# Adding a token's two one-hot rows on VectorE before the rank product of a mixture-of-experts router

**Trace summary.** How to read it: one execution, slowest core, us unless ns; L and a number is a source line. 1 busy time by engine, 2 the same in 40 slices (tenths; PEclk the granted TensorE clock), 3 DMA queues, 4 the chain that set the end, 5 groups by cost and what they waited for, 6 DMA issues and landing times.

```text
span 377.0 us, 8724 instructions
## 1 busy us (share of the span) xinstructions
PE 367.0 (97%) x2688; PEld 337.0 (89%) x2689; DVE 266.6 (71%) x771; ACT 224.4 (60%) x466; POOL 225.4 (60%) x253
## 2 busy tenths in 40 slices
PE   8899999999999999999899999999999999999994
PEld 8789888898988889898778999999999999888884
DVE  4678697978979788876686965565565555347995
ACT  3683966839385693936555466766766766432230
POOL 3101515667667666755777656776676767719672
PEclk9999999999999999999999999999999999999998
DMA  8997991450716235673669679855655675769994
GB/s 260 393 296 212 290 394 75 158 210 28 294 45 265 98 140 224 248 287 101 242 198 329 207 250 288 268 169 180 185 164 178 207 231 201 281 237 417 414 391 172
DMA packets 44561, 86.93 MB, mean 231 GB/s; under 512 B 6633, under 2 KB 31342, under 8 KB 42736
## 3 DMA queue, kind: packets, MB, share of 16 engines
q1 hardware_dynamic: 36720, 68.28, 53.2%
q0 software_dynamic: 6864, 16.93, 11.9%
q10 hardware_dynamic: 944, 1.32, 1.1%
HBM read 48.19 MB, written 42.40 MB: 240 GB/s over the span
## 4 chain that ended last, share of the span: by engine, by line
PE 89%; DVE 6%; ACT 1%; issue 1%; DMA 1%; DVEq 0%; SPq 0%
PE bank L1286 72%; PE bank L1515 4%; PE bank L1293 3%; PE bank L1403 3%; PE bank L1541 2%; DMA x<-in_L_attn_x 1%; PE bank L1333 1%; PE bank L1335 1%; PE bank L1343 1%; DVE res_early L1246 1%; DVE cxT_lo L885 1%; DVE res_early L1105 1%; DVE res_late L1246 0%; PE bank L1355 0%; DVE pT_lo L885 0%
## 5 line engine op out<-in xcount | busy, mean ns | idle before, releaser
L642 POOL DMA_INDIRECT y_by_token<-cy,dest x79 | 77.8, 985 | 34.1 <-issue 18.7
L600 POOL DMA_INDIRECT rows_by_expert<-xn,slot x64 | 62.7, 980 | 22.9 <-issue 19.8
L679 ACT ACTIVATE xn<-x,shift,rstd 128x256 f32 (+1 forms) x58 | 30.2, 591 | 38.1 <-POOL shift L583 38.1
L1286 PE MATMUL bank<-we_hi,cxT_hi 128*128 (+1 forms) x158 | 46.2, 292 | 0.3 <-DVE cxT_lo L885 0.3
L1286 PE MATMUL bank<-we_hi,cxT_lo 128*128 (+1 forms) x158 | 44.5, 281 | 0.0
L1286 PE MATMUL bank<-we_lo,cxT_hi 128*128 (+1 forms) x158 | 44.4, 281 | 0.0
L1286 PE MATMUL bank<-v_hi,pT_hi 128*128 128x256 f32 x128 | 36.9, 288 | 0.0
L1286 PE MATMUL bank<-v_lo,pT_hi 128*128 128x256 f32 x128 | 36.2, 283 | 0.0
L1286 PE MATMUL bank<-v_hi,pT_lo 128*128 128x256 f32 x128 | 36.1, 282 | 0.0
L575 POOL TENSOR_SCALAR var_eps<-mean_var 128x4 f32<-128x4 f32 x14 | 3.2, 228 | 53.0 <-DVE mean_var L907 52.7
L885 DVE TENSOR_TENSOR chT_lo<-bank,chT_hi 128x512 fp32r<-128x512 f32 (+1 forms) x20 | 13.7, 684 | 27.9 <-ACT chT_hi L663 27.9
(11 more groups left out here) (244 smaller groups left out, 1201.5 us busy)
## 6 DMA issues: line engine op xcount, KB each, us to landing
cx<-rows_by_expert SPq DMA_DIRECT2D x80, 130.0 KB
y<-y_by_token SPq DMA_DIRECT2D x16, 512.0 KB, 10.9
we_hi_dram<-we_hi_part SPq DMA_DIRECT2D x7, 768.0 KB, 4.8
x_dram<-x SPq DMA_DIRECT2D x8, 512.0 KB, 2.8
x<-in_L_attn_x SPq DMA_DIRECT2D x7, 512.0 KB, 7.4
x2T_dram<-x2T_a SPq DMA_DIRECT2D x3, 1024.0 KB
we_hi<-we_hi_dram SPq DMA_DIRECT2D x1, 3072.0 KB, 10.9
rows_by_expert<-pads SPq DMA_DIRECT2D x1, 2080.0 KB
```

Of the source, the lines that this page charges most:

```text
L600: g.indirect_dma_start(rows_by_expert, bass.IndirectOffsetOnAxis(ap=slot[par][:, c:c + 1], axis=0), xn2[par][:, c % NT, :], None).then_inc ...
L642: g.indirect_dma_start(y_by_token, bass.IndirectOffsetOnAxis(ap=dest[m][:, s:s + 1], axis=0), cy[m % 2][:, s, :], None, bounds_check=2 * T ...
L679: last = a.activation(dst[:, j, 0:D], src, ACT.Identity, bias=shift[k][:, j:j + 1], scale=rstd[k][:, j:j + 1])
L1286: last = t_.matmul(dst, l, r, start=(n == 0), stop=(n == 3 * len(terms) - 1))
```

**Starting point.**

| | before |
|---|---|
| median of three runs | 379.1 us (378.7 to 379.35) |
| the profiled execution | 378.77 us, span 377.0 us |
| granted TensorE clock | 0.997 |
| TensorE busy | 367.0 us (97%), 2688 matmuls |
| VectorE busy | 266.6 us (71%), 771 instructions |
| ScalarE busy | 224.4 us (60%) |
| GpSimd busy | 225.4 us (60%) |
| chain that ended last | TensorE 89%, VectorE 6%, others 1% or less each |

**Computes.**

```python
# x: [8, 512, 256]
x = x + attention(layernorm(x))                  # q k^T, softmax, times v, for each batch
xf = layernorm(x).reshape(4096, 256)
shared = silu(xf @ Sg) * (xf @ Su) @ Sd
probs = softmax(xf @ Wr)                         # [4096, 16]
topk_p, topk_i = top_k(probs, 2)
cw = zeros(4096, 16); cw[t, topk_i[t]] += topk_p[t]
routed = sum over e of (silu(xf @ Wg[e]) * (xf @ Wu[e]) @ Wd[e]) * cw[:, e]
return x + routed + shared
```

**Modification.** VectorE writes the one-hot rows as before, and then adds the two choices into a new tile `chosen` ([128, 64], bf16). The addition waits for the comparison by a semaphore of its own (`rt_hot_k`), and TensorE now waits for the addition. `rank` runs its products over `chosen`, once: one with `before` and four with `ones`, five a batch. `onehot` stays, since the choice of rows in `route_b` still reads it.

```diff
+        chosen = sb("chosen", [P, NT * E], BF16)
...
-                                 ALU.is_equal).then_inc(S["rt_hot"], 1)
+                                 ALU.is_equal).then_inc(S["rt_hot_k"], 1)
+                dve.wait_ge(S["rt_hot_k"], i + 1)
+                v_.tensor_tensor(chosen[:, :], onehot[:, 0, :], onehot[:, 1, :], ALU.add).then_inc(S["rt_hot"], 1)
...
                 pe.wait_ge(S["rt_hot"], i + 1)
-                for k in range(K):
-                    t_.matmul(bank[at][:, 0:NT * E], before[:, :], onehot[:, k, :], start=(k == 0), stop=False,
-                              skip_group_check=True)
-                for k in range(K):
-                    for j in range(NT):
-                        last = t_.matmul(bank[at][:, (j + 1) * E:(NT + 1) * E].rearrange("p (c e) -> p c e", e=E),
-                                         ones[:, :],
-                                         onehot[:, k, j * E:(j + 1) * E].unsqueeze(1).to_broadcast([P, NT - j, E]),
-                                         start=False, stop=(k == K - 1 and j == NT - 1), skip_group_check=True)
+                t_.matmul(bank[at][:, 0:NT * E], before[:, :], chosen[:, :], start=True, stop=False, skip_group_check=True)
+                for j in range(NT):
+                    last = t_.matmul(bank[at][:, (j + 1) * E:(NT + 1) * E].rearrange("p (c e) -> p c e", e=E), ones[:, :],
+                                     chosen[:, j * E:(j + 1) * E].unsqueeze(1).to_broadcast([P, NT - j, E]),
+                                     start=False, stop=(j == NT - 1), skip_group_check=True)
                 last.then_inc(S["rank_done"], 1)
```

More of the change, by code:

```diff
@@ L271, in block_kernel @@
             x1_out x2T_out
-            logitsT_done logitT_read logits_done logit_read rt_top rt_pick rt_hot rt_over rt_exp rt_sum
+            logitsT_done logitT_read logits_done logit_read rt_top rt_pick rt_hot_k rt_hot rt_over rt_exp rt_sum
             rank_done rank_read rt_row rt_rowpick rt_slot rt_best row_end
```

**After the run.** Slower: a run takes 2.1% more time than it did.

The changed kernel takes 386.98 us (median of six runs, 386.31 to 387.7) against 378.81 us (378.67 to 379.35): ratio 1.0213, with a 95% interval of 1.0202 to 1.0225. It is 8.2 us slower; the forecast was 378.6 us, about the time before.

The account below looks back on a forecast made before the run. TensorE was taken to set the pace, except where it waits on VectorE in batches 6 and 7. Savings of 0.84 us less 0.5 us for additions gave about -0.35 us; leaning a little lower, 378.6 us, range 377.9 to 379.5 us.

Parts of the forecast that it names:

- six batches with 0.14 us less on TensorE: Rank products of batches 0 to 5: five instead of ten save TensorE 0.14 us a batch, -0.84 us in all.
- two additions of 0.25 us on the path: VectorE's additions in batches 6 and 7, where TensorE waits on VectorE's chain: +0.25 us each, about +0.5 us.
- there batch 6 gains nothing and pays 0.25 us: After the last attention batch TensorE waits for xn behind VectorE's residual: no gain from shorter products, addition costs 0.25 us.
- In batches 0 to 5 the addition is free: VectorE's addition costs nothing in batches 0 to 5: TensorE reaches the rank product some four microseconds after the comparison.
- The sizes of the operations: Estimates at the rank product: VectorE's addition 0.25 us a batch, five TensorE products about 0.14 us instead of 0.28 us.
- The addition of the last batch: Batch 7's routing, from VectorE's comparison to the subtractions TensorE awaits: pays 0.25 us, and the shorter product gains nothing.
- The rival that was named, a fixed cost of changing products: Ten products' 0.28 us is mostly switching cost, which five pay too; only two additions remain: 379.6 us; no separate chance.

**Why the prediction was wrong.**

The forecast was 378.6 us, from 379.1 us: six batches with 0.14 us less on TensorE, and two additions of 0.25 us on the path. The kernel took 387.0 us.

**The step that failed is the price of batch 6, "there batch 6 gains nothing and pays 0.25 us".** It took the addition of the last attention batch for a delay of its own length. The main cause of the 8.2 us is something that no term of the sum contained: GpSimd blocks an operation of VectorE. VectorE's scaling of the softmax sums (128 x 4 numbers) starts at 188.57 us instead of 188.12 us: its batch came 0.23 us later out of the batches ahead, and its own addition brought 0.22 us. There GpSimd's subtraction of 128 x 1536, recorded from 189.06 to 192.58 us, blocks it: the scaling takes 4.04 us instead of 0.16 us. The last batch's normalised rows, on which TensorE waits, come 4.1 us later; TensorE has 0.30 us of work in 4 us and then runs in part at a granted clock of 0.50 (1.2 GHz), which costs 1.6 us more.

With GpSimd's subtraction made to wait for the reciprocal behind the scaling, the kernel was 2.4 us above the one before instead of 8.2 us: the block cost 5.8 us. And in the kernel before, two additions in batch 6 alone, with all ten products, made the same block (4.02 us) and 384.0 us. Either part of the delay alone made none: with one addition in batch 6 of the kernel before the scaling took 0.16 us, and so it did in the changed kernel with batch 6 put back to ten products and no addition. That one addition did not even cost the 0.25 us: the kernel took 378.7 us, as without it, and the 0.51 us for which VectorE had sat idle ahead of the last step of the statistics (192.23 us) were gone. The Trainium skill says, on the page SBUF — State Buffer, in Who interferes with whom, that a tensor_scalar can use the pair of SBUF ports that VectorE shares with GpSimd, and that the one that issues first holds the pair for the whole instruction while the other fully blocks. By that rule a delay that lets GpSimd issue first costs the rest of the subtraction and not the delay; the trace agrees, since the scaling ended 0.03 us after the subtraction.

**A second part of the loss, 1.2 us, is the same sort of thing at the end.** VectorE's fifth add of expert rows and GpSimd's eighth sum of y rows both work on 128 x 1024 numbers in SBUF, and the one that started second took longer in every case shown. Before, the add started 0.45 us earlier and took 1.22 us, and the sum 3.02 us. In the changed kernel the sum started 0.33 us earlier, the add took 3.15 us, and TensorE waited 2.2 us for dh_lo, which VectorE makes behind the add, instead of 0.2 us. With the subtraction's wait added the sum was still first by 0.26 us, the add took 3.21 us, and TensorE waited 2.5 us. With the order restored by one more wait, on GpSimd ahead of its eighth sum, the kernel was 1.1 us above the one before instead of 2.4 us. In the kernel before, VectorE's add put off past the sum's start took 3.35 us, and that execution 381.2 us. Why VectorE came later to this point than GpSimd in the changed kernel was not traced. The Trainium skill has this too, in the same section: a VectorE operation with two SBUF inputs contends with a GpSimd operation that reads SBUF. The traces agree: one of the two took its usual 1.22 or 2.39 us and the other 0.6 us or more beyond its own.

**"In batches 0 to 5 the addition is free": this step failed as well.** TensorE did get its 0.13 us a batch at the product (0.15 us for five, 0.28 us for ten), and yet the transposes ahead of the last softmax started at 176.22 us, after 176.21 us before. TensorE's own next need of the sum, some 4 us away, was the wrong thing to look at: behind the addition stand the residual, the statistics, GpSimd's shift and ScalarE's normalisation, and behind these in ScalarE's order the exponentials that TensorE waits for: 0.3 us there in the changed kernel, nothing before. Put behind the residual in those batches, with GpSimd made to wait both at its subtraction and at its eighth sum, the addition let the transposes start 0.57 us earlier, that wait was gone, and the kernel took 380.04 instead of 380.69 us, though its end differed too.

**The sizes of the operations were right.** The addition cost 0.23 us (0.25 us estimated), the five products 0.15 us (0.14 us). The addition of the last batch delayed the subtractions behind it, which TensorE awaits, by 0.21 us, as priced, and from that batch's router logits to the first product of the experts the loss grew from 5.7 to 5.9 us. The rival that was named, a fixed cost of changing products, did not come: half of the products took about half of the time.

**What is left, 1.1 us,** after both collisions are eased, was not taken apart by a run. In the profiled execution with the order restored the last normalised rows came 0.4 us later than before (196.47 against 196.09 us), the first product of the experts 0.6 us (210.46 against 209.84 us), and TensorE then waited 0.8 us for dh_lo instead of 0.2 us. That the shorter product would make a kernel without these waits faster than the one before was not shown.

**What to carry to other kernels.**

Before an operation is put into an engine's stream, look not only at who needs its result, but at every operation behind it: does another engine start something long that can block one of these, as GpSimd's subtraction did, shortly after it runs today? Such a distance is no slack to spend: of the 0.91 us between the starts of the scaling and the subtraction, 0.20 us could be used up at no cost, while 0.44 us cost 5.3 us (one and two additions in batch 6). Where the order matters, hold it with a semaphore on the engine that has time, and check that the hold doesn't make a new end.

**What the runs showed of the hardware.**

- The block begins earlier than the trace's start of the GpSimd operation. The scaling was free when it started 0.71 and 0.70 us ahead of the subtraction's recorded start, and blocked at 0.49 and 0.47 us. The Trainium skill, on the page Perfetto Trace Analysis, in GPSIMD Engine Instruction, calls a GpSimd instruction's span in a profile unreliable; this case's numbers fit that.
- Part of a scatter holds the scaling too. In the four runs in which GpSimd's subtraction had to wait for the reciprocal, the scaling started 0.33, 0.52, 0.55 and 0.56 us into the scatter ahead of it (recorded for 0.96 us) and took 0.16, 0.16, 0.38 and 0.37 us; the two longer ones ended 0.03 us ahead of the scatter's recorded end. In the two kernels with the block the scaling started 0.50 and 0.51 us into that scatter; whether the scatter or already the subtraction took hold there, no run separates.
- In the changed kernel with batch 6 put back to ten products and no addition, a reciprocal of the same 128 x 4 numbers started at 188.57 us, 0.50 us ahead of the subtraction, and took 0.18 us, where the scaling at 188.57 us was held in the changed kernel. And VectorE's residual, with one tensor in PSUM and one in SBUF, ran through GpSimd's subtraction at its usual 0.4 to 0.5 us an operation. So it is not VectorE as a whole that stops, but some of its operations.
- A wait of 3.9 us on TensorE cost another 1.6 us by the clock; the kernel before with two additions in batch 6 shows the fall to 0.50 as well, behind a wait of 3.5 us. Shorter waits at the end came out both ways: behind 2.2 us in the changed kernel the clock fell to 0.53 (378 to 380 us), and behind 2.5 us with GpSimd's subtraction made to wait TensorE's last products ran at 1.00 (372 to 376 us).
